# The down products of a fused RWKV-6 and FP4 layer in three one-pass terms, with the chunk's work in another order and three input buffers

## The chip, the cores and the metric

The kernel runs on one core of a Trainium2 chip. The time is the device time of one execution in microseconds (us); before the change three runs took 760.86, 770.0 and 773.11 us, median 770.0. PE is the matmul engine (PEld its weight loads), DVE the vector engine, ACT the scalar engine, POOL the third elementwise engine, SP the engine that issues the DMA.

## The reference

For an input x of 4 x 1024 x 256 the layer is x + attention(norm(x)) + ffn(norm(x)). The attention mixes each token with the one before (five streams with a low-rank correction), projects k, v, r, g, and runs a recurrence with a decaying 64 x 64 state for each of 16 pairs of batch and head. The feed-forward part quantises its inputs and its weights to a grid of 4-bit values in blocks of 16:

```python
    gate = fp4_linear(x, w_gate)
    y = fp4_linear(x, w_up)
    h = jax.nn.silu(gate) * y
    return fp4_linear(h, w_down)      # 704 -> 256; quantises h and w_down first
```

`fp4_linear(x, w)` scales each block by its largest magnitude / 6, rounds to the grid 0, 0.5, 1, 1.5, 2, 3, 4, 6, scales back and multiplies. All is float32.

## The kernel before

The 1024 tokens are cut into 8 chunks (`step`) of 128; a chunk holds all 4 batches. Each engine has its own list of instructions in a fixed order, written out by hand as `front(step)`, `levels(step)` and, once, `finish`; semaphores tie the lists together. DVE, ACT and POOL run chunks 2 to 6 as a loop, PE has all chunks written out.

`front(step)` computes the mixes and projections of a chunk and, between them, finishes the chunk before (`prev`). `levels(step)` builds the attention matrix of 128 tokens in seven doublings (`level` 0 to 6 on PE, line 413 and for the last lines 396 and 403; after each one `rescale` on DVE, line 1052, multiplies queries and keys by decays, and `keep_level` or `keep_block` stores the block). `recurrence` (lines 459, 463) then applies matrix and state. `finish` ends the last chunk, with no next one to overlap.

The feed-forward part of a chunk has 4 rows of 128 tokens (one per batch, b = 0 to 3), each in two halves (u = 0 to 7):

- `gate_up(u)` on PE (line 358): 12 products of 128 x 128 by 352 columns into `gu`. The operands are split into a high and a low part of type F32R, and three terms (hi hi, hi lo, lo hi) are summed. A product of F32R takes one pass and is one record in the trace; a float32 product leaves two records, of two passes each.
- `silu(u)` on ACT (line 711), `ffn_product(u)` on DVE (line 1000), then for a whole row `ffn_scale` (lines 1007, 1009, 898), `hidden_abs` on ACT (line 719), `ffn_round` (lines 902, 904) on DVE, `scale_hidden` on POOL (line 1278).
- `hidden_transposes(b)` on PE (line 370): six transposes into `ft`, five of 128 columns and one of 64. They wait for POOL and for `add_down(b - 1)`, since the result of `down` lies in the same buffer.
- `hidden(b)` on ACT (lines 731, 732) copies `ft` to `hxt`; `down(b)` on PE (line 377) multiplies it, as plain float32, with the weights `wdn`: six products with 256 columns, the last with 64 rows instead of 128. `add_down(b)` on DVE (line 1029) adds the result to the sum `fo`.

In `prev`'s part of `front` rows 1 and 2 are transposed and multiplied, row 0 is transposed at the end of `levels`, row 3 in the next `levels`. `fo` starts as ACT's copy of the input chunk `xl` (line 820), after which `xl` is loaded again. The sum of the chunk's attention (`add_attention`, line 1103) and of row 3 goes to the buffer `ot` and from there to memory.

```python
            def down(step, b):
                pe.wait_ge(s_hxt, before(step, 4) + b + 1)
                for t in range(KT):
                    w = P if t < KT - 1 else REST
                    mm = pe.matmul(dn, hxt[0:w, t, :], wdn[0:w, t, :], start=(t == 0), stop=(t == KT - 1))
                mm.then_inc(s_dn, 1)

            def ffn_round(step, b):
                v.wait_ge(s_habs, before(step, 4) + b + 1)
                round_to_grid(row_blocks(b), blocked(hmg[:])).then_inc(s_hqn, 1)
```

## Time and profile before

| | |
|---|---|
| runs | 760.86, 770.0, 773.11 us |
| profiled execution | 768.44 us, its span 766.6 us |
| mean granted PE clock | 0.957 |
| busy PE / DVE / ACT / POOL | 645.3 / 572.0 / 299.9 / 270.5 us |
| shares of the span | 84% / 75% / 39% / 35% |
| shares of the chain that ended last | PE 46%, DVE 24%, issue 14%, POOL 6%, ACT 6% |
| down products, line 377 | 98.7 us busy in 384 records |

The span is the time from the first to the last instruction. Busy time is the union of an engine's instructions. A matmul's own duration is longer than its distance to the next, because they overlap; distances of starts tell the rate. An idle time is shown in square brackets before the instruction that ended it, with what released it.

### The profile page before, as it was taken

How to read it: one execution, taken by the hardware profiler on the slowest of the kernel's cores; microseconds unless marked ns; L12 is line 12 of the kernel's file. 1: busy time of each engine (PE TensorE's matmuls, PEld its weight loads, DVE VectorE, ACT ScalarE, POOL GpSimd, SP SyncE). 2: the span in 40 equal slices, each digit the busy share in tenths (PEclk: the TensorE clock that was granted, in tenths of full speed). 3: DMA queues.
4: the chain of work that ended last, by engine and by line, in shares of the span. 5: the costliest groups of instructions: out<-in, count | busy, mean ns of one | idle time of the engine just before them, and what ended most of it. 6: DMA issues, size and time to landing. Idle time of an engine off the chain costs nothing.

```text
span 766.6 us, 16990 instructions
## 1 busy us (share of the span) xinstructions
PE 645.3 (84%) x7002; PEld 473.5 (62%) x7002; DVE 572.0 (75%) x925; ACT 299.9 (39%) x492; POOL 270.5 (35%) x166
## 2 busy tenths in 40 slices
PE   0386769898998989898998989898898989899876
PEld 0143657467856667567756677467766577567754
DVE  1799775787878786887767787787767787778743
ACT  1134045442625335433525236342625335342411
POOL 2466214531363314531362314531353313631140
PEclk9978679999999999999999999999999999999998
DMA  6100000000000000000000000000000000000000
GB/s 197 59 0 28 2 2 1 1 27 3 29 1 0 29 28 3 1 28 3 29 0 1 29 2 29 1 27 3 29 0 1 28 3 29 1 1 3 29 1 27
DMA packets 14080, 13.74 MB, mean 18 GB/s; under 512 B 2048, under 2 KB 13760, under 8 KB 14016
## 3 DMA queue, kind: packets, MB, share of 16 engines
q1 hardware_dynamic: 14016, 12.76, 5.2%
q8 instruction: 55, 0.90, 0.5%
q14 instruction: 9, 0.07, 0.0%
HBM read 8.56 MB, written 4.19 MB: 17 GB/s over the span
## 4 chain that ended last, share of the span: by engine, by line
PE 46%; DVE 24%; issue 14%; POOL 6%; ACT 6%; SPq 2%; DMA 1%; DVEq 0%; ACTq 0%; POOLq 0%
PE ft L377 11%; PE gu L358 10%; DVE xx L986 5%; PE pair L413 4%; POOL xx L1272 3%; PE pair L344 3%; PE pair L492 3%; PE ft L370 3%; DVE hsc L1007 2%; PE pair L459 2%; PE pair L463 2%; DVE hv L1000 2%; DVE dt L1036 2%; POOL xv L1253 2%; PE pair L333 1%
## 5 line engine op out<-in xcount | busy, mean ns | idle before, releaser
L358 PE MATMUL gu<-wgu_hi,xqt_hi 128*128 128x352 f32 x256 | 91.3, 357 | 21.7 <-DVE hv L1000 20.5
L1278 POOL TENSOR_TENSOR raw<-hv,hsc 128x704 f32<-128x704 f32 x32 | 44.4, 1387 | 181.5 <-DVE hv L904 181.5
L377 PE MATMUL ft<-wdn,raw 128*128 128x256 f32 (+1 forms) x384 | 98.7, 400 | 4.5 <-ACT raw L732 4.4
L1272 POOL TENSOR_TENSOR xx<-xx,xnt 128x1024 f32<-128x1024 f32 x32 | 70.2, 2194 | 87.1 <-DVE xx L986 87.1
L344 PE MATMUL pair<-xx,wproj 128*128 128x512 f32 x192 | 91.2, 620 | 4.5 <-POOL xx L1272 4.5
L986 DVE SCALAR_TENSOR_TENSOR xx<-pair,vec,dxt 128x512 f32<-128x512 f32 x80 | 55.5, 744 | 52.3 <-PE pair L333 52.3
L377 PEld LDWEIGHTS ft<-wdn,raw 128*128 128x128 f32 (+1 forms) x384 | 70.0, 194 | 27.3 <-issue 14.3
L358 PE MATMUL gu<-wgu_lo,xqt_hi 128*128 128x352 f32 x256 | 84.0, 328 | 0.0
L358 PE MATMUL gu<-wgu_hi,xqt_lo 128*128 128x352 f32 x256 | 84.0, 328 | 0.0
L711 ACT ACTIVATE sg<-gu 128x352 f32<-128x352 f32 x64 | 29.6, 462 | 138.1 <-PE gu L358 138.0
L1052 DVE TENSOR_TENSOR rk_all<-rk_all,dt 128x1024 f32<-128x1024 f32 x56 | 73.1, 1305 | 10.5 <-PE pair L403 6.9
L413 PE MATMUL pair<-rk_all 64*64 64x32 f32 x3072 | 56.1, 223 | 20.2 <-DVE bon L1197 11.5
L344 PEld LDWEIGHTS pair<-xx,wproj 128*128 128x128 f32 x192 | 35.9, 197 | 59.4 <-issue 59.4
L358 PEld LDWEIGHTS gu<-wgu_hi,xqt_hi 128*128 128x128 f32 x256 | 49.4, 193 | 33.5 <-DVE hv L1000 25.0
L413 PEld LDWEIGHTS pair<-rk_all 64*64 64x64 f32 x3072 | 51.0, 138 | 29.7 <-issue 17.8
L358 PEld LDWEIGHTS gu<-wgu_lo,xqt_hi 128*128 128x128 f32 x256 | 49.5, 193 | 0.2
L1000 DVE TENSOR_TENSOR hv<-gu,sg 128x352 f32<-128x352 f32 x64 | 33.4, 522 | 21.4 <-ACT sg L711 21.4
L358 PEld LDWEIGHTS gu<-wgu_hi,xqt_lo 128*128 128x128 f32 x256 | 49.4, 193 | 0.0
L719 ACT ACTIVATE hmg<-hv 128x704 bf16<-128x704 f32 x32 | 25.3, 791 | 54.2 <-DVE hv L898 54.2
L731 ACT COPY raw<-ft 128x640 f32<-128x640 f32 x32 | 22.1, 692 | 60.0 <-PE ft L370 59.8
L1260 POOL TENSOR_TENSOR dxt<-xnt 128x1024 f32<-128x1024 f32 x8 | 15.2, 1894 | 73.6 <-ACT xnt L644 73.6
L370 PE MATMUL ft<-consts,raw 128*128 128x128 f32 x192 | 28.5, 286 | 14.9 <-POOL raw L1278 13.6
(147 smaller groups left out, 1335.8 us busy)
## 6 DMA issues: line engine op xcount, KB each, us to landing
xl<-in_x SPq DMA_DIRECT2D x8, 512.0 KB, 3.7
out<-raw SPq DMA_DIRECT2D x8, 512.0 KB, 2.8
raw<-in_w_gu SPq DMA_DIRECT2D x1, 1408.0 KB, 9.8
wproj<-in_w_proj SPq DMA_DIRECT2D x1, 1280.0 KB, 6.8
raw<-in_w_dn SPq DMA_DIRECT2D x1, 704.0 KB, 10.1
wblora<-in_b_lora SPq DMA_DIRECT2D x10, 32.0 KB, 1.7
walora<-in_w_lora SPq DMA_DIRECT2D x1, 160.0 KB, 2.9
wtdb<-in_td_b SPq DMA_DIRECT2D x2, 64.0 KB, 2.2
```

The costliest lines, as they stand in the source:

```text
L344: mm = pe.matmul(to[:, h * N:(h + 1) * N], wproj[:, w, k, h * P:(h + 1) * P], xx[:, f, k, :], start=(k == 0), stop=(k == HALVES - 1))
L358: mm = pe.matmul(gu[:, part * 512:part * 512 + HI], xs[:, k, b * L:(b + 1) * L], ws[:, k, c0:c0 + HI], start=(n == 0), stop=(n == len(term ...
L370: tr = pe.transpose(ft[0:w, t * P:(t + 1) * P], hx[:, b % 2, t * P:t * P + w], ident_sb)
L377: mm = pe.matmul(dn, hxt[0:w, t, :], wdn[0:w, t, :], start=(t == 0), stop=(t == KT - 1))
L413: mm = pe.matmul(to[half, c0:c0 + HS // 2].rearrange("p (n m) -> p n m", m=m), kk[rows, hb, half], odd, start=True, stop=True)
L711: act.activation(sg[:, u % 2, :], gu[:, 0:HI], ACT.Silu).then_inc(s_sg, 1)
L719: act.activation(blocked(hmg[:]), row_blocks(b), ACT.Abs, scale=HALF_STEP).then_inc(s_habs, 1)
L986: ins = v.scalar_tensor_tensor(xx[:, f, h, :], src[:, h * N:(h + 1) * N], lam, dxt[:, h, :], ALU.add, ALU.mult)
L1000: v.tensor_tensor(hidden_blocks(u), blocked(gu[:, 512:512 + HI]), blocked(sg[:, u % 2, :]), ALU.mult).then_inc(s_hm, 1)
L1052: v.tensor_tensor(odd_even, odd_even, bcast(over, m), ALU.mult).then_inc(s_up, 1)
L1272: pool.tensor_tensor(x3, x3, xnt0, ALU.add).then_inc(s_xx, 1)
L1278: pool.tensor_tensor(blocked(hx[:, b % 2, :]), row_blocks(b), bcast(hsc[:, b % 2, 0, :], BLOCK), ALU.mult).then_inc(s_hx, 1)
```

## The change

- `down`: the high part of the transposed row (`hxt_hi`, ACT's copy, now of type F32R), its low part (`hxt_lo`, the new `hidden_low` on DVE, two subtractions from `ft` of 640 and of 128 columns), and the weights in a high and a low part, give 18 F32R products where 6 float32 products stood.
- three buffers for the input chunk; the sum is built in `xl` itself, so ACT's copies to `fo` and to `vlow` go.
- another order on every engine: row 0 is transposed after `recurrence` instead of at the end of `levels`; `down(0)`, `down(1)`, `down(2)` stand behind the `gate_up` beside them and not ahead; `down(3)` and the `gate_up` of `levels` move by a level; `gate_up(3)` is split around `level` 6; the statistics of the next chunk (`head_stats`, `head_rstd`, `head_xn`) move from `levels` to `front`; `y_scale` on POOL stands directly behind `y_centre`.
- the last rescaling multiplies 512 instead of 1024 elements on DVE (`last_queries`), its other half is eight small multiplications on ACT (`last_keys`).
- `recurrence` does all state products first; the product of `near` takes 64 rows instead of 128.
- the loops of DVE, ACT and POOL are written out.

Cut to its core (moves on ACT and POOL and the first chunk's part are left out):

```diff
+XBUFS = 3
...
-                    sp.wait_ge(s_xn, before(step))
-                sp.dma_start(xl[:], x_v[step]).then_inc(s_xl, 16)
+                if step >= XBUFS:
+                    sp.wait_ge(s_att, through(step - XBUFS))
+                    sp.wait_ge(s_xn, through(step - XBUFS))
+                sp.dma_start(xl[:, step % XBUFS], x_v[step]).then_inc(s_xl[step % XBUFS], 16)
...
+            def gate(step, u):
...
-                                       start=(n == 0), stop=(n == len(terms) - 1))
-                mm.then_inc(s_gu, 1)
+                ffn_part(u, 0).then_inc(s_gate, 1)
+            def up(u):
+                ffn_part(u, 1).then_inc(s_gu, 1)
+            def gate_up(step, u):
+                gate(step, u)
+                up(u)
...
             def down(step, b):
-                pe.wait_ge(s_hxt, before(step, 4) + b + 1)
-                for t in range(KT):
+                pe.wait_ge(s_hlo, before(step, 4) + b + 1)
+                terms = [(hxt_hi, ws, t) for t in range(KT) for ws in (wdn_hi, wdn_lo)] + [(hxt_lo, wdn_hi, t) for t in range(KT)]
+                for n, (hs, ws, t) in enumerate(terms):
                     w = P if t < KT - 1 else REST
-                    mm = pe.matmul(dn, hxt[0:w, t, :], wdn[0:w, t, :], start=(t == 0), stop=(t == KT - 1))
+                    mm = pe.matmul(dn, hs[0:w, t, :], ws[0:w, t, :], start=(n == 0), stop=(n == len(terms) - 1))
                 mm.then_inc(s_dn, 1)
...
-                pe.wait_ge(s_keep, through(step, KEPT))
                 pe.wait_ge(s_up, through(step, 7))
+                pe.wait_ge(s_keep, before(step, KEPT) + 2)
                 if later(step):
                     pe.wait_ge(s_state, before(step))
                 for hb in range(HBS):
-                    if hb == HBS // 2 and more:
-                        head_transposes(step + 1)
+                    for t in (slice(0, HS), slice(HS, L)):
+                        pe.matmul(pair[0][t, hb * P:(hb + 1) * P], rr[:, hb, t], state[:, hb, :], start=(hb % 4 == 0), stop=False)
+                pe.wait_ge(s_keep, through(step, KEPT))
+                if more:
+                    head_transposes(step + 1)
+                for hb in range(HBS):
                     h, b = hb // B, hb % B
                     to, n = pair[0][:, hb * P:(hb + 1) * P], b * HALVES + h
-                    for t in (slice(0, HS), slice(HS, L)):
-                        pe.matmul(to[t], rr[:, hb, t], state[:, hb, :], start=True, stop=False)
                     for q in range(2):
-                        for t in (slice(0, HS), slice(HS, L)):
-                            keys, values = (far, vv) if t.start else (near, vlow)
-                            mm = pe.matmul(to[t, q * HS:(q + 1) * HS], keys[:, q * HBS + hb, :], values[:, n, q], start=False, stop=(q == 1))
+                        u = q * HBS + hb
+                        pe.matmul(to[0:HS, q * HS:(q + 1) * HS], near[0:HS, u, :], vv[0:HS, n, q], start=False, stop=(hb % 4 == 3 and q == 1))
+                        mm = pe.matmul(to[HS:L, q * HS:(q + 1) * HS], far[:, u, :], vv[:, n, q], start=False, stop=(hb % 4 == 3 and q == 1))
                 mm.then_inc(s_ymm, 1)
...
                     recurrence(prev)
-                    down(prev, 0)
+                    hidden_transposes(prev, 0)
                     pe.wait_ge(s_xnt, through(step))
+                    pe.wait_ge(s_k6, through(prev))
                     for hb in range(HBS):
...
                     pe.wait_ge(s_ktok, through(prev))
                     for hb in range(HBS):
                         h, b = hb // B, hb % B
...
                 if tail:
-                    down(prev, 1)
+                    gate_up(prev, 5)
...
                 pe.wait_ge(s_wxx, through(step))
...
-                    hidden_transposes(prev, 2)
                 pe.wait_ge(s_mix, before(step, 5) + 3)
...
                     y_transposes(prev)
+                    hidden_transposes(prev, 2)
+                    gate_up(prev, 6)
                     down(prev, 2)
-                    gate_up(prev, 6)
                 pe.wait_ge(s_dec, through(step))
...
-                pe.wait_ge(s_g, through(step))
+                if tail:
+                    pe.wait_ge(s_hxt, through(step - 1, 4) - 1)
                 for hb in range(HBS):
                     c0 = 2 * (hb // B)
                     for t in (slice(0, HS), slice(HS, L)):
...
+                pe.wait_ge(s_bon, through(step))
                 if tail:
                     hidden_transposes(step - 1, 3)
                 gate_up(step, 0)
                 level(step, 2)
+                if tail:
+                    down(step - 1, 3)
+                level(step, 3)
                 gate_up(step, 1)
-                level(step, 3)
+                level(step, 4)
                 gate_up(step, 2)
-                level(step, 4)
-                gate_up(step, 3)
                 level(step, 5)
-                if tail:
-                    down(step - 1, 3)
+                gate(step, 3)
                 level(step, 6)
+                up(3)
                 if not tail:
                     weight_transposes(GU_GROUPS)
                     weight_transposes(GU_GROUPS + 1)
                     pe.wait_ge(s_wev, len(weight_groups))
-                hidden_transposes(step, 0)
+                    pe.wait_ge(s_wlo, len(weight_groups))
             pe.wait_ge(s_const, 16 * CONST_LOADS)
...
+            def last_keys(step):
+                act.wait_ge(s_lev, through(step, 7))
+                for hb in range(HBS):
+                    at = DT_AT[HS] + 2 * hb + 1
+                    ins = act.mul(kk[:, hb, 0:HS], kk[:, hb, 0:HS], dt[:, at:at + 1])
+                    if hb < HBS - 1:
+                        ins.then_inc(act_own, act_did.one())
...
+                keep_block(step, 4)
+                silu(step, 2)
+                keep_block(step, 5)
+                silu(step, 3)
                 hidden_abs(step, 0)
-                silu(step, 2)
-                keep_block(step, 4)
-                silu(step, 3)
-                keep_block(step, 5)
                 keep_far(step)
+                last_keys(step)
                 if not tail:
                     weight_copy(GU_GROUPS)
                     weight_copy(GU_GROUPS + 1)
                 if more:
-                    head_xn(step + 1)
+                    head_xnt(step + 1)
                 hidden_abs(step, 1)
-                hidden(step, 0)
-                if more:
-                    head_xnt(step + 1)
             act.wait_ge(s_pinit, 1)
...
+            def hidden_low(step, b):
+                v.wait_ge(s_hxt, before(step, 4) + b + 1)
+                if b or later(step):
+                    v.wait_ge(s_dn, before(step, 4) + b)
+                v.tensor_tensor(hxt_lo[:, 0:KT - 1, :], ft[:, 0:(KT - 1) * P].rearrange("p (t n) -> p t n", n=P),
+                                hxt_hi[:, 0:KT - 1, :].bitcast(F32), ALU.subtract).then_inc(dve_own, dve_did.one())
+                v.tensor_tensor(hxt_lo[0:REST, KT - 1, :], ft[0:REST, (KT - 1) * P:KT * P], hxt_hi[0:REST, KT - 1, :].bitcast(F32),
+                                ALU.subtract).then_inc(s_hlo, 1)
...
+            def last_queries(step):
+                v.wait_ge(s_lev, through(step, 7))
+                v.wait_ge(s_up, before(step, 7) + 6)
+                over = dt[:, DT_AT[HS]:DT_AT[HS] + 2 * HBS].rearrange("p (n two) -> p n two", two=2)[:, :, 0]
+                v.tensor_tensor(rr[:, :, HS:L], rr[:, :, HS:L], bcast(over, HS), ALU.mult).then_inc(s_up, 1)
...
+            def front(step):
+                prev = step - 1
+                y_bonus(prev)
+                hidden_low(prev, 0)
+                shift_mix(step)
+                y_stats(prev)
+                ffn_product(prev, 4)
+                add_down(prev, 0)
+                add_state(prev)
+                if step + 1 < CHUNKS:
+                    head_stats(step + 1)
+                hidden_low(prev, 1)
+                ffn_product(prev, 5)
+                stream(step, W_MIX, 0, pair[0])
+                stream(step, K_MIX, 1, pair[1])
+                add_down(prev, 1)
+                ffn_scale(prev, 2)
+                stream(step, V_MIX, 2, pair[1])
+                ffn_round(prev, 2)
+                head_norm(step)
+                hidden_low(prev, 2)
+                decay_tree(step)
+                gated(prev)
+                add_down(prev, 2)
+                ffn_product(prev, 6)
+                stream(step, R_MIX, 3, pair[1])
+                head_round(step)
+                add_attention(prev)
+                stream(step, G_MIX, 4, pair[0])
+                ffn_product(prev, 7)
+                ffn_scale(prev, 3)
+                products(step)
+                ffn_round(prev, 3)
             def finish(step):
+                hidden_low(step, 0)
                 y_bonus(step)
-                add_down(step, 0)
                 y_stats(step)
                 ffn_product(step, 4)
+                add_down(step, 0)
+                hidden_low(step, 1)
+                ffn_product(step, 5)
                 add_down(step, 1)
-                ffn_product(step, 5)
                 ffn_scale(step, 2)
                 ffn_round(step, 2)
                 ffn_row(step, 3)
+                hidden_low(step, 2)
                 gated(step)
                 add_down(step, 2)
                 add_attention(step)
+                hidden_low(step, 3)
...
+            def levels(step, tail=True):
                 v.wait_ge(s_tree, through(step))
                 rescale(step, 0)
-                v.wait_ge(s_bonmm, through(step))
-                if later(step):
-                    v.wait_ge(s_vb, before(step))
-                v.tensor_copy(bon[:].rearrange("p b (h q) -> p h b q", q=2), pair[0][:].rearrange("p (h b c) -> p h b c", h=HALVES, b=B)[:, :, :, 0:2]).then_inc(s_bon, 1)
+                bonus(step)
+                input_low(step)
+                rescale(step, 1)
                 keep_level(step, 0)
-                rescale(step, 1)
+                if tail:
+                    hidden_low(step - 1, 3)
                 keep_level(step, 1)
                 ffn_product(step, 0)
                 rescale(step, 2)
                 keep_level(step, 2)
+                if tail:
+                    add_down(step - 1, 3)
+                rescale(step, 3)
+                keep_level(step, 3)
                 ffn_product(step, 1)
-                rescale(step, 3)
-                ffn_scale(step, 0)
-                keep_level(step, 3)
+                rescale(step, 4)
+                row_scales(step, 0)
                 ffn_product(step, 2)
-                rescale(step, 4)
+                rescale(step, 5)
+                row_normalise(step, 0)
+                ffn_product(step, 3)
+                last_queries(step)
+                if not tail:
+                    weight_low_down(GU_GROUPS)
+                    weight_low_down(GU_GROUPS + 1)
                 ffn_round(step, 0)
-                if more:
-                    head_stats(step + 1)
-                ffn_product(step, 3)
-                rescale(step, 5)
-                if tail:
-                    add_down(step - 1, 3)
-                rescale(step, 6)
                 ffn_scale(step, 1)
...
+                scale_hidden(prev, 1)
+                y_centre(prev)
+                y_scale(prev)
+                if step + 1 < CHUNKS:
+                    head_rstd(step + 1)
                 add_x_decay(step)
```

DVE at the turn from one chunk to the next, before (names: `hv` the feed-forward row, `hmg` its magnitudes, `yy` the attention's result, `xmt` the first mix, `gnst` its statistics, `fo` the sum):

```order
L902 SCALAR_TENSOR_TENSOR hv<-hmg,hv 128x44x16
L904 SCALAR_TENSOR_TENSOR hv<-hmg,hv 128x44x16
L1080 TENSOR_TENSOR yy<-pair,raw 128x2x4x128
L973 SCALAR_TENSOR_TENSOR xmt<-dxt,vec,xnt 128x512 x2
L1029 TENSOR_TENSOR fo<-ft,fo 128x256
L1088 BN_STATS gnst<-yy 128x6 x16
```

The same place in the change:

```order
L927 SCALAR_TENSOR_TENSOR hv<-hmg,hv 128x44x16
L929 SCALAR_TENSOR_TENSOR hv<-hmg,hv 128x44x16
L1154 TENSOR_TENSOR yy<-pair,raw 128x2x4x128
L993 TENSOR_TENSOR hxt_lo<-ft,hxt_hi 128x640
L995 TENSOR_TENSOR hxt_lo<-ft,hxt_hi 64x128
L1024 SCALAR_TENSOR_TENSOR xmt<-dxt,vec,xnt 128x512 x2
L1162 BN_STATS gnst<-yy 128x6 x16
```

And there, from the last of seven small rows on these statistics:

```order
L964 TENSOR_SCALAR gns<-gns 128x16
L1052 TENSOR_TENSOR hv<-gu,sg 128x22x16
L1086 TENSOR_TENSOR xl<-ft,xl 128x256
L1186 TENSOR_TENSOR state<-pair,state 64x8x64 x2
L1003 BN_STATS lnst<-xl 128x6 x4
```

The low part of row 0 has come in behind `y_bonus`, and the addition of row 0, for which PE's transposes of row 1 wait, has moved behind the statistics and a product.

DVE at the end of `levels`, before (`rk_all` queries and keys, `hsc` the scales of a row):

```order
L1000 TENSOR_TENSOR hv<-gu,sg 128x22x16
L1052 TENSOR_TENSOR rk_all<-rk_all,dt 128x2x16x32
L1052 TENSOR_TENSOR rk_all<-rk_all,dt 128x2x8x64
L1007 TENSOR_REDUCE hsc<-hv 128x44
L1009 RECIPROCAL hsc<-hsc 128x44
```

And in the change:

```order
L1052 TENSOR_TENSOR hv<-gu,sg 128x22x16
L1109 TENSOR_TENSOR rk_all<-rk_all,dt 128x2x16x32
L923 SCALAR_TENSOR_TENSOR hv<-hv,hsc 128x44x16
L1052 TENSOR_TENSOR hv<-gu,sg 128x22x16
L1116 TENSOR_TENSOR rk_all<-rk_all,dt 128x8x64
L927 SCALAR_TENSOR_TENSOR hv<-hmg,hv 128x44x16
```

The product of the last half row now stands between the last two rescalings, and since its PE part ends behind `level` 6, the last rescaling waits for it.

## Rows read from the trace of the kernel before

**Rows 1.** Windows: stretch, length, busy of PE, PEld, DVE, ACT, POOL, PEclk, DMA.
```profile
292.00:378.00 86.00, 77.72 (x858) 57.19 (x856) 67.16 (x111) 37.01 (x63) 31.01 (x18) 0.98 0.04 14
...
374.00:376.00 2.00, 2.00 (x34) 2.00 (x30) 1.14 (x2) 1.78 (x4) 0.00 (x0) 0.50 0.00 0
```

**Rows 2.** Timeline of POOL (start, us, what): shifts of chunks 1, 2 and 7.
```profile
120.35 1.90 POOL L1260 TENSOR_TENSOR dxt<-xnt 128x1024 f32<-128x1024 f32 x1 [13.32 <-ACT xnt L644]
...
206.89 1.90 POOL L1260 TENSOR_TENSOR dxt<-xnt 128x1024 f32<-128x1024 f32 x1 [8.32 <-ACT xnt L644]
...
640.38 1.90 POOL L1260 TENSOR_TENSOR dxt<-xnt 128x1024 f32<-128x1024 f32 x1 [7.50 <-ACT xnt L644]
```

**Rows 3.** Timeline of PE, 300 to 374: idle of over half a microsecond.
```profile
318.50 0.87 PE L370 MATMUL ft<-consts,raw 128*128 128x128 f32 x6 [1.96 <-POOL raw L1278]
...
349.67 1.14 PE L413 MATMUL pair<-rk_all 64*64 64x32 f32 x64 [1.60 <-DVE bon L1197]
...
363.32 0.42 PE L358 MATMUL gu<-wgu_hi,xqt_hi 128*128 128x352 f32 x1 [2.02 <-DVE hv L1000]
...
370.26 0.40 PE L396 MATMUL pair<-rk_all 64*128 64x64 f32 x2 [0.70 <-issue]
...
372.67 0.58 PE L459 MATMUL pair<-state,rk_all 128*64 128x128 f32 x4 [0.58 <-ACT far L684]
```

**Rows 4.** Timeline of PE: a `down` and the `gate_up` behind it.
```profile
321.30 1.25 PE L377 MATMUL ft<-wdn,raw 128*128 128x256 f32 x5
...
321.30 2.32 PE L377 MATMUL ft<-wdn,raw 128*128 128x256 f32 x10
...
323.56 0.29 PEld L377 LDWEIGHTS ft<-wdn,raw 64*128 64x128 f32 x2 [0.33 <-issue]
...
324.18 0.43 PE L358 MATMUL gu<-wgu_hi,xqt_hi 128*128 128x352 f32 x1
324.45 0.32 PE L358 MATMUL gu<-wgu_lo,xqt_hi 128*128 128x352 f32 x1
...
326.05 0.32 PE L358 MATMUL gu<-wgu_hi,xqt_lo 128*128 128x352 f32 x1
```

**Rows 5.** Timeline of PE near the end, at half clock.
```profile
742.48 0.49 PE L358 MATMUL gu<-wgu_lo,xqt_hi 128*128 128x352 f32 x1
...
744.53 0.49 PE L358 MATMUL gu<-wgu_hi,xqt_lo 128*128 128x352 f32 x1
```

**Rows 6.** DVE's groups by shape: count, busy us, mean ns, idle before.
```profile
L904 DVE SCALAR_TENSOR_TENSOR hv<-hmg,hv 128x704 f32<-128x704 bf16 x32 | 28.6, 892 | 1.1
...
L1029 DVE TENSOR_TENSOR fo<-ft,fo 128x256 f32<-128x256 f32 x24 | 10.0, 417 | 4.9 <-PE ft L377 4.9
...
L1174 DVE TENSOR_TENSOR xqt_lo<-gu,xqt_hi 128x1024 fp32r<-128x1024 f32 x8 | 9.8, 1224 | 13.2 <-ACT xqt_hi L650 13.2
```

**Rows 7.** Timeline of DVE and POOL, 297 to 333.
```profile
297.05 2.11 DVE L1088 BATCH_NORM_STATS2 gnst<-yy 128x6 f32<-128x64 f32 x16
...
300.28 0.53 DVE L1000 TENSOR_TENSOR hv<-gu,sg 128x352 f32<-128x352 f32 x1
...
329.53 2.17 POOL L1272 TENSOR_TENSOR xx<-xx,xnt 128x1024 f32<-128x1024 f32 x1 [8.95 <-DVE xx L986]
329.80 2.98 DVE L902 SCALAR_TENSOR_TENSOR xv<-xmg,xv 128x1024 f32<-128x1024 bf16 x1
```

**Rows 8.** Timeline of PE and DVE in `finish`.
```profile
723.51 3.05 PE L377 MATMUL ft<-wdn,raw 128*128 128x256 f32 x12
...
730.27 3.05 PE L377 MATMUL ft<-wdn,raw 128*128 128x256 f32 x12 [0.94 <-ACT raw L732]
...
750.54 4.68 PE L377 MATMUL ft<-wdn,raw 128*128 128x256 f32 x12 [3.50 <-ACT raw L732]
750.71 0.89 DVE L904 SCALAR_TENSOR_TENSOR hv<-hmg,hv 128x704 f32<-128x704 bf16 x1
...
759.96 2.95 PE L377 MATMUL ft<-wdn,raw 128*128 128x256 f32 x12
```

More of the change, by code:

```diff
@@ L295, in _ @@
             load(2)
-            store(0)
-            with sp.Fori(2, CHUNKS - 1) as step:
-                load(step + 1)
-                store(step - 1)
-            store(CHUNKS - 2)
-            store(CHUNKS - 1)
+            for step in range(CHUNKS):
+                if step + XBUFS < CHUNKS:
+                    load(step + XBUFS)
+                store(step)
             sp.wait_ge(s_store, 16 * CHUNKS)
@@ L346, in project, with ffn_part @@
                 return mm
-            def gate_up(step, u):
+            def ffn_part(u, part):
                 b, hh = u // 2, u % 2
+                terms = [(k, xs, ws) for k in range(HALVES) for xs, ws in ((xqt_hi, wgu_hi), (xqt_hi, wgu_lo), (xqt_lo, wgu_hi))]
+                c0 = part * I + hh * HI
+                for n, (k, xs, ws) in enumerate(terms):
+                    mm = pe.matmul(gu[:, part * 512:part * 512 + HI], xs[:, k, b * L:(b + 1) * L], ws[:, k, c0:c0 + HI],
+                                   start=(n == 0), stop=(n == len(terms) - 1))
+                return mm
+            def gate(step, u):
                 if u == 0:
@@ L507, in front @@
                 if tail:
-                    gate_up(prev, 5)
+                    down(prev, 1)
                 pe.wait_ge(s_wxx, through(step))
@@ L815, in front @@
                     silu(prev, 7)
-                act.wait_ge(s_xl, through(step, 16))
-                if later(step):
-                    act.wait_ge(s_att, before(step))
-                act.copy(fo[:], xl[:]).then_inc(s_res, 1)
+                else:
+                    head_xn(step + 1)
                 act.wait_ge(s_rmm, through(step))
@@ L835, in finish @@
             def finish(step):
+                hidden(step, 0)
                 silu(step, 4)
@@ L874, in _ @@
             levels(1)
-            with act.Fori(2, CHUNKS - 1) as step:
+            for step in range(2, CHUNKS - 1):
                 act_did.next_step(step)
@@ new lines, in add_attention, with add_state @@
+                v.tensor_tensor(ot, pair[1][:].rearrange("p (b c) -> p b c", b=B), xl[:, step % XBUFS], ALU.add).then_inc(s_att, 1)
+            def add_state(step):
+                v.wait_ge(s_kv, through(step))
+                v.wait_ge(s_sdec, through(step))
+                for q in range(2):
+                    rows = slice(q * HS, q * HS + HS)
+                    kv = pair[1][rows, :].rearrange("p (n j) -> p n j", j=P)[:, :, q * HS:(q + 1) * HS]
+                    own = state[rows, :, q * HS:(q + 1) * HS]
+                    ins = v.tensor_tensor(own, kv, own, ALU.add)
+                    if q == 0:
+                        ins.then_inc(dve_own, dve_did.one())
+                ins.then_inc(s_state, 1)
@@ L1166, in front, with products @@
+            def products(step):
                 v.wait_ge(s_r, through(step))
@@ L1231, in _ @@
             levels(1)
-            with v.Fori(2, CHUNKS - 1) as step:
+            for step in range(2, CHUNKS - 1):
                 dve_did.next_step(step)
@@ L1237, in _ @@
             front(CHUNKS - 1)
-            levels(CHUNKS - 1, more=False)
+            levels(CHUNKS - 1)
             finish(CHUNKS - 1)
@@ L1353, in _ @@
             head_rstd(0)
-            front(0, tail=False)
-            levels(0, tail=False)
+            first_front(0)
+            levels(0)
             pool_did.next_step(1)
@@ L1358, in _ @@
             levels(1)
-            with pool.Fori(2, CHUNKS - 1) as step:
+            for step in range(2, CHUNKS - 1):
                 pool_did.next_step(step)
@@ L1364, in _ @@
             front(CHUNKS - 1)
-            levels(CHUNKS - 1, more=False)
+            levels(CHUNKS - 1)
             finish(CHUNKS - 1)
```

243 lines of the change are left out of this document (111 added, 132 removed).

## The prediction

> **What bounds the kernel now.** I read the windows by chunk first. In the stretch from 292 to 378 us PE is busy 77.7 of 86.0 us and DVE 67.2 [rows 1]: no engine is full, PE is nearest to it. The shift on POOL, which opens each chunk, starts at 120.35 in chunk 1 and at 640.38 in chunk 7 [rows 2]; six chunks in 520.0 us are 86.7 each. Before them lie 120 us of the first chunk, behind them 126 of chunk 7 and its `finish`.
>
> Then the idle times of PE in that chunk. Five are over half a microsecond: 1.96 before the transposes of row 2, which wait for POOL's scaling, 1.60 before `level` 1, which waits for DVE's `bon`, 2.02 before `gate_up(3)`, which waits for DVE's product of the half row before, 0.70 and 0.58 around the last level [rows 3], 6.9 together. Three more of 0.2 to 0.6, not shown, make it 8.1. So PE's work sets the chunk, and a tenth on top is waiting. The third term is the clock: right behind the last of these waits the granted clock was 0.50, which is 1.2 of 2.4 GHz, from 374 to 376 [rows 1], in the state products of the recurrence.
>
> **The down products.** Today ten full records of a `down` come 0.214 us apart: five end 1.25 us after the start and ten 2.32 [rows 4]. The last weight tile has 64 rows instead of 128; its load stands idle 0.33 us before it starts, and from the first record to the next `gate_up` it is 324.18 - 321.30 = 2.88 us [rows 4]. Ten records are 2.14 of them, two more 0.43, so 0.31 are the price of going from 128 rows to 64 and back.
>
> Now come 18 one-pass products of 256 columns, and they go to 64 rows and back twice, 0.62 us. What one such product costs the trace does not show; the nearest row is one of 352 columns. Its distance is (326.05 - 324.45) / 10 = 0.160 us at full clock [rows 4], and (744.53 - 742.48) / 7 = 0.293 at half clock [rows 5]. The second is 0.83 ns per column; half of that would be 0.147 at full clock, so 0.013 there is not streaming. If all but the streaming goes away, 256 columns cost 0.107. If 0.160 is a floor that has nothing to do with columns (each product also loads 128 weight columns), they cost 0.160. I see no row that decides and take the middle, 0.134: 18 x 0.134 + 0.62 = 3.03, or 0.15 more than now; the ends are 2.55 (0.33 less) and 3.50 (0.62 more). Four rows a chunk: **+0.6 us** (-1.3 to +2.5). That is all on PE's own path.
>
> A page of the Trainium skill gives another result: "TensorE: Matmul & The Clock Gate", section "Back-to-back issue gap", has N/2.4 + 2.5 ns between warm products. By it 352 columns would come 0.149 us apart, and the row says 0.160; 256 columns would cost 0.109, a `down` 2.58. That is close to my lower end, and its time stands among the rivals.
>
> **What DVE pays.** `hidden_low` is two subtractions. From 417 ns for 256 columns and 1224 for 1024 [rows 6] a column is 1.05 ns with 148 ns fixed: 640 columns take 0.82 and 128 columns 0.28, 1.10 a row, 4.4 a chunk. The last rescaling halves, 1.22 to 0.69. DVE goes from 67.2 to about 71 of some 85, so it does not become the bound by its sum; it matters where PE waits for it.
>
> **The new order, wait by wait.** I went through one chunk, letting each instruction start when its engine and its inputs are free.
> - In `levels` 1.60 and 2.02 go: `bon` and the subtraction behind it now come before the second rescaling and PE has a transposition and a `gate_up` to do; `gate_up(3)` has a level more of distance. So do 0.70 and 0.58. New there: the last half-row product (0.52) and `last_queries` (0.69) both stand between the end of `gate_up(3)` and the recurrence, 1.2 us, and about 0.4 in small waits. The 0.9 of the transposes of row 0 moves to `front`, no gain.
> - In `front`, `down(0)` now waits for `hidden_low(0)`, which DVE reaches after the rounding of row 1 (two operations of 0.89), `y_bonus` (1.2) and itself (1.1). That rounding meets POOL's shift. Two SBUF inputs on DVE and a POOL operation do not run together: rounding took 2.98 us where POOL had begun 0.27 us before it for 2.17 [rows 7], against 1.22 for as many elements [rows 6]. I get 1.35 us of PE idle.
> - The transposes of row 1 wait for the addition of row 0, now behind the mix (1.5), the statistics (300.28 - 297.05 = 3.2 [rows 7]), a product and itself: 5.6 us, while PE has about 3.9 of work: 1.75 idle.
> - The transposes of row 2 keep a wait: rounding row 2 now starts with POOL's addition for the same stream, and is held as above; 1.3 instead of 1.96. `down(2)` waits 0.3 for its low part, which is behind the normalisation of the next chunk.
>
> Together 6.3 instead of 8.1: **-1.8 us**. ACT has more than half its time free; its two copies that go gain nothing, nor does the third input buffer, since no idle time of PE above ends with a load. Writing out the loops gains nothing that I can see: chunk 1, written out on all engines already, takes 206.89 - 120.35 = 86.5 [rows 2], as long as the mean. The clock: the fall costs 1 to 2 us in a chunk that has it; with as many waits of 1 to 2 us left I count half as gained, **-0.6 us**.
>
> A chunk: -1.8 + 0.6 - 0.6 = -1.8; chunks 1 to 7, seven times: -12.6.
>
> **`finish` pays.** There is nothing beside it to hide the low parts. (a) `down(1)` starts 730.27 - 723.51 = 6.8 us after the recurrence [rows 8]. In the change the transposes of row 0, `gate_up(4)`, `hidden_low(0)`, `down(0)`, the statistics on DVE and the addition come first, then transposes, copy and low part: 11.5, so +4.7. (b) `down(2)` starts at 750.54, with ACT's copy; its low part must come behind the rounding that ends at 750.71 + 0.89 = 751.6 and takes 1.1: 752.7, +2.2 [rows 8]. (c) `down(3)` follows the output projection at once, at 759.96 [rows 8]; its low part now stands behind `add_attention` (1.2) and takes 1.1, with two changes of engine: +2.5. Sum +9.4, and four downs at +0.15: **+10.0**. The first chunk I count at nothing: 2.4 us of statistics move earlier on DVE, the weights' low parts add about as much behind `level` 6, and the transposes of row 0, 1.5 at half clock, go.
>
> The profiled execution took 768.4 us, the median of the runs is 770.0: 768.4 - 12.6 + 10.0 = 765.8, **766 us**.
>
> **Rivals.** With p for one product, and all else as above, the time is 768.4 - 16.8 + 9.4 + 32 x (18p - 2.26) (28 downs in seven chunks, four at the end; 2.26 is 2.88 less 0.62).
> 1. *The product costs its streaming.* At 0.107 the time is 750, at 0.109 751, a gain of over 2% below 0.114. The rule of the page would give this. For it: the half-clock distance is streaming alone. Against: 0.160 at full clock is not.
> 2. *The waits hide better than I count*, because gaps on DVE move by less than a microsecond: half of the 6.3 us gone is 22 us, 744.
> 3. *The weight load is not hidden.* A product of 256 columns streams for 0.107, and each has a load of 128 columns before it. If what the trace shows for 352 columns is a load's pace, and 256 hide less of it, the products keep the distance of 0.214 that records of 256 columns have now: 18 x 0.214 + 0.62 = 4.47, 32 x 1.59 = 51 us, 804 in all. From p = 0.17 it is slower by over 2%. The same page, "Part 3: Packing small matmuls", says that loads overlap running products only when their row group differs, which speaks against the change; the row at 0.160, with a load for each product, speaks against it in full.
> 4. *Alternating rows in the recurrence.* `near` has 64 rows now, `far` 128; if each of 32 products pays a tenth of a microsecond, as the change of rows does in `down`, 3.2 us a chunk: 766 + 26 = 792.
>
> Chances: forecast (756 to 784, no change) 0.46; rivals 1 and 2 together 0.34, faster; rivals 3 and 4 together 0.20, slower. A difference under 2%, 754.6 to 785.4 against the median, is about what cannot be told from none. The range reaches from 742, a little below rival 2, to 788: outside lie both first rivals at once, and the upper ends of 3 and 4. Without rivals it would be 752 to 780.
>
> **What would show it.** Distance of records in the new down line: 0.13 and a `down` of 3.0 us; 0.11 means rival 1, 0.16 the upper end, over 0.17 rival 3. PE's idle time before the transposes of row 1 (1.7 us, released by DVE), before `down(0)` (1.4), before the first state product (1.2), before the transposes of row 2 (1.3). A chunk of 85 us from shift to shift. From the last recurrence to the end 53 us instead of 43. Distances of `near` and `far` as before. Most easily wrong are p, whose 0.01 us is 5.8 us of time, and the collisions of DVE and POOL, which shift by tenths.

## The result, and the profile after

The changed kernel takes 818.3 us (median of 4 runs, 813.7 to 818.6) against 771.6 of the kernel before beside it: 1.068 times as long, 95% interval 1.055 to 1.080. The forecast was 766, its range 742 to 788. The profiled execution took 818.55 us, 50.1 more than that of before.

| | before | after |
|---|---|---|
| span | 766.6 us | 816.7 us |
| mean granted PE clock | 0.957 | 0.918 |
| busy PE / DVE / ACT / POOL | 645.3 / 572.0 / 299.9 / 270.5 us | 716.9 / 608.0 / 299.1 / 274.1 us |

I read POOL's timeline first, for the shift that opens a chunk, as [rows 2].

```profile
122.25 1.89 POOL L1344 TENSOR_TENSOR dxt<-xnt 128x1024 f32<-128x1024 f32 x1 [2.85 <-ACT xnt L661]
...
663.75 1.89 POOL L1344 TENSOR_TENSOR dxt<-xnt 128x1024 f32<-128x1024 f32 x1 [1.21 <-ACT xnt L661]
```

Six chunks take 541.5 us, 90.25 each where 86.7 was measured before and 84.9 forecast: +21.5. The stretch ahead of them is 1.9 longer, the one behind them 153.0 in place of 126.2.

Is PE waiting? These are its idle times of 0.2 us and more in one chunk, the answer to [rows 3], and under them the window of that chunk (columns as in [rows 1]).

```profile
320.50 0.84 PE L378 MATMUL ft<-consts,raw 128*128 128x128 f32 x6 [0.21 <-DVE xl L1086]
...
327.99 0.38 PE L386 MATMUL ft<-wdn_hi,hxt_hi 128*128 128x256 f32 x1 [0.22 <-DVE hxt_lo L995]
...
333.70 3.67 PE L343 MATMUL pair<-xx,wproj 128*128 128x512 f32 x8 [0.42 <-POOL xx L1356]
...
340.73 0.87 PE L378 MATMUL ft<-consts,raw 128*128 128x128 f32 x6 [1.16 <-POOL raw L1362]
...
368.14 1.14 PE L422 MATMUL pair<-rk_all 64*64 64x32 f32 x64 [0.34 <-DVE rk_all L1109]
...
384.83 0.40 PE L405 MATMUL pair<-rk_all 64*128 64x64 f32 x2 [0.23 <-ACT near L689]
...
388.29 1.97 PE L465 MATMUL pair<-state,rk_all 128*64 128x128 f32 x32 [1.27 <-DVE rk_all L1116]
```

```profile
302.04:392.64 90.60, 86.62 (x902) 64.77 (x901) 72.65 (x118) 37.24 (x69) 31.63 (x19) 0.94 0.04 13
```

It waits less than before, 4.0 of 90.6 us. PE is busy 86.6 us where it was 77.7: the loss is in PE's own instructions. Here is the recurrence on PE's timeline, `near` (64 rows) and `far` (128 rows) in turn. The rows of a product are the partitions that it sums over, the first number in 64*64. "x2" are the two records of one float32 product.

```profile
300.61 0.33 PE L474 MATMUL pair<-vv,near 64*64 64x64 f32 x2
300.86 0.33 PE L475 MATMUL pair<-vv,far 128*64 128x64 f32 x2
301.12 0.32 PE L474 MATMUL pair<-vv,near 64*64 64x64 f32 x2
...
304.35 0.47 PE L474 MATMUL pair<-vv,near 64*64 64x64 f32 x2
304.75 0.47 PE L475 MATMUL pair<-vv,far 128*64 128x64 f32 x2
...
311.61 1.54 PE L378 MATMUL ft<-consts,raw 128*128 128x128 f32 x6
```

Starts lie 0.255 us apart at first and 0.40 from 304 on; the 32 products take 11.0 us (300.61 to 311.61). Before, both had 128 rows; four of them stand here, eight records:

```profile
287.90 0.22 PE L463 MATMUL pair<-vlow,near 128*64 128x64 f32 x1
287.93 0.22 PE L463 MATMUL pair<-vv,far 128*64 128x64 f32 x1
...
288.11 0.22 PE L463 MATMUL pair<-vv,far 128*64 128x64 f32 x1
```

Seven distances in 0.21 us: 0.03 for a record, 0.06 for a product, 1.9 us for all 32. So a recurrence is 9.1 us longer. The windows of the changed kernel show that this is the pace and the clock together (PEclk is the third number from the end):

```profile
302.00:304.00 2.00, 2.00 (x17) 1.46 (x18) 1.32 (x1) 0.65 (x1) 1.89 (x1) 0.98 0.00 0
304.00:306.00 2.00, 2.00 (x12) 1.41 (x11) 1.57 (x2) 0.00 (x0) 0.32 (x1) 0.50 0.00 0
...
314.00:316.00 2.00, 2.00 (x15) 2.00 (x14) 1.93 (x4) 2.00 (x9) 0.00 (x0) 0.96 0.00 0
```

In these rows PE reads as fully busy, 2.00 of 2.00, and yet the granted clock falls to 0.50, 1.2 of 2.4 GHz; it is 0.50 in each window from 304 to 314 and 0.96 behind them. A modelled busy time hides the gap between two products; the distance of starts shows it.

Last the new `down`, PE's timeline, the answer to [rows 4]:

```profile
316.34 0.28 PE L386 MATMUL ft<-wdn_hi,hxt_hi 128*128 128x256 f32 x1
316.46 0.28 PE L386 MATMUL ft<-wdn_lo,hxt_hi 128*128 128x256 f32 x1
...
317.40 0.28 PE L386 MATMUL ft<-wdn_lo,hxt_hi 128*128 128x256 f32 x1
317.61 0.38 PE L386 MATMUL ft<-wdn_hi,hxt_hi 64*128 64x256 f32 x1
317.83 0.28 PE L386 MATMUL ft<-wdn_lo,hxt_hi 64*128 64x256 f32 x1
318.04 1.17 PE L386 MATMUL ft<-wdn_hi,hxt_lo 128*128 128x256 f32 x6
319.14 1.15 PE L496 MATMUL pair<-vv,ktok 128*64 128x64 f32 x32
```

Nine distances in 1.06 us are 0.118 each; the three around the 64-row products are 0.21, 0.22 and 0.21. The middle one has no change of rows in it. The weight loads (PEld) show where it comes from:

```profile
317.29 0.19 PEld L386 LDWEIGHTS ft<-wdn_lo,hxt_hi 128*128 128x128 f32 x1
317.61 0.18 PEld L386 LDWEIGHTS ft<-wdn_hi,hxt_hi 64*128 64x128 f32 x1
```

The load at 317.29 starts 0.11 us ahead of its product (317.40), that of the first 64-row product at 317.61, with its product. So a change lengthens two distances, the one to it and the next. A `down` takes 319.14 - 316.34 = 2.80 us, not more than the 2.88 of before.

### The profile page after: what moved, and what is told of

Read it like the earlier page. It is cut to its first block and busy times, and to the rows that moved or that the text cites. A ratio compares the mean times of both kernels' runs of the same rounds, so it can differ in the third digit from the quotient of the medians.

```text
span 816.7 us, 16952 instructions
## 1 busy us (share of the span) xinstructions
PE 716.9 (88%) x7194; PEld 536.1 (66%) x7194; DVE 608.0 (74%) x992; ACT 299.1 (37%) x540; POOL 274.1 (34%) x165
## 5 line engine op out<-in xcount | busy, mean ns | idle before, releaser
L1356 POOL TENSOR_TENSOR xx<-xx,xnt 128x1024 f32<-128x1024 f32 x32 | 80.6, 2520 | 89.0 <-DVE xx L1037 89.0
L352 PE MATMUL gu<-wgu_hi,xqt_hi 128*128 128x352 f32 x256 | 95.7, 374 | 4.2 <-DVE hv L1052 4.2
L352 PE MATMUL gu<-wgu_lo,xqt_hi 128*128 128x352 f32 x256 | 85.8, 335 | 0.0
L1109 DVE TENSOR_TENSOR rk_all<-rk_all,dt 128x1024 f32<-128x1024 f32 x48 | 58.9, 1227 | 25.1 <-PE pair L422 24.8
L758 ACT CAST hxt_hi<-ft 128x640 fp32r<-128x640 f32 x32 | 22.2, 693 | 148.0 <-PE ft L378 148.0
L386 PE MATMUL ft<-wdn_hi,hxt_hi 128*128 128x256 f32 x192 | 56.4, 321 | 10.1 <-DVE hxt_lo L995 9.7
L1376 POOL TENSOR_TENSOR gns<-gns,expo 128x16 f32<-128x16 f32 x8 | 23.3, 2911 | 95.1 <-DVE gns L964 95.1
L386 PEld LDWEIGHTS ft<-wdn_hi,hxt_hi 128*128 128x128 f32 x192 | 37.7, 196 | 23.3 <-DVE hxt_lo L995 17.8
L475 PE MATMUL pair<-vv,far 128*64 128x64 f32 x256 | 50.5, 289 | 0.0
L386 PE MATMUL ft<-wdn_lo,hxt_hi 128*128 128x256 f32 x192 | 50.2, 289 | 0.0
```

Source lines behind the costliest of these rows:

```text
L352: mm = pe.matmul(gu[:, part * 512:part * 512 + HI], xs[:, k, b * L:(b + 1) * L], ws[:, k, c0:c0 + HI], start=(n == 0), stop=(n == len(term ...
L386: mm = pe.matmul(dn, hs[0:w, t, :], ws[0:w, t, :], start=(n == 0), stop=(n == len(terms) - 1))
L475: mm = pe.matmul(to[HS:L, q * HS:(q + 1) * HS], far[:, u, :], vv[:, n, q], start=False, stop=(hb % 4 == 3 and q == 1))
L1109: v.tensor_tensor(odd_even, odd_even, bcast(over, m), ALU.mult).then_inc(s_up, 1)
L1356: pool.tensor_tensor(x3, x3, xnt0, ALU.add).then_inc(s_xx, 1)
L1376: pool.tensor_tensor(gns[:, 3, :], gns[:, 1, :], expo[:], ALU.pow).then_inc(pool_own, pool_did.one())
```

## The experiments

Theory A: the change between 64 and 128 rows from product to product holds PE up. Rival B: the new order does, all state products first, and the sums of four heads started and stopped as one group. Rival C: a product of 64 rows is slow by itself. Medians are of several runs, ratios against the kernel before on the same chip. Numbers 4, 6, 7 and 8 ran on another chip than the other numbers: there the kernel before takes 772.6 us, elsewhere 769, and a difference between the two groups is uncertain by these 3 us.

**1. `near` at 128 rows again**, all else as in the change; ACT's copy `vlow`, which this needs, is back too.

```diff
-  pe.matmul(to[0:HS, ...], near[0:HS, u, :], vv[0:HS, n, q], ...)
+  pe.matmul(to[0:HS, ...], near[:, u, :], vlow[:, n, q], ...)
```

> Only the rows of near go back to 128 (with the zero-filled copy vlow as before); order, three-term down and buffers stay as in the change. Theory A, the change of 64 and 128 rows from product to product is what costs: the 32 products, 11.0 us in the changed kernel (300.61 to 311.61), return to 64 records at 0.03 us, 1.9 us; 9.1 us a recurrence, eight of them: 818 - 73 = 745 us, and the clock no longer falls there. Rival C, a product of 64 rows is slow by itself: the same 745. Rival B, the slow pace comes from the new order (all state products first, one accumulation group per four heads): 818, distances of 0.25 us stay.

763.4 us, ratio 0.990 (0.987 to 0.993): 55 us less than the change, B is out. PE's timeline has `near` records 0.058 us apart again (five distances in 0.29 us), with one of `far` between them. It also shows why the time is not 745; under it the window of one chunk:

```profile
284.12 1.97 PE L466 MATMUL pair<-state,rk_all 128*64 128x128 f32 x32 [1.62 <-DVE rk_all L1118]
...
287.21 0.22 PE L475 MATMUL pair<-vlow,near 128*64 128x64 f32 x1
...
287.50 0.22 PE L475 MATMUL pair<-vlow,near 128*64 128x64 f32 x1
...
289.06 0.87 PE L379 MATMUL ft<-consts,raw 128*128 128x128 f32 x6
...
294.16 0.39 PE L387 MATMUL ft<-wdn_hi,hxt_hi 128*128 128x256 f32 x1 [1.43 <-DVE hxt_lo L997]
...
299.52 0.85 PE L379 MATMUL ft<-consts,raw 128*128 128x128 f32 x6 [1.29 <-DVE xl L1088]
...
319.75 0.87 PE L379 MATMUL ft<-consts,raw 128*128 128x128 f32 x6 [1.15 <-POOL raw L1364]
```

```profile
288.48:371.65 83.17, 76.68 (x907) 57.61 (x904) 72.47 (x118) 38.15 (x70) 31.64 (x18) 1.00 0.04 14
```

The waits before `down(0)` and before the transposes of row 1, which the slow recurrence had covered, are back: 2.5 of the 9.1 us. Such a chunk takes 83.2 us, 6.5 of them waiting.

**2. All `near` products first, then all `far`**, with 64 and 128 rows: one change of rows in place of 31.

```diff
-  for hb in range(HBS):          # near and far in turn
+  for hb in range(HBS): ...      # the 16 near products
+  for hb in range(HBS): ...      # the 16 far products
```

> near keeps 64 rows, but all 16 near products come first and then all 16 far products: one change of rows in place of 31. A: about 2.2 us for the 32 products, 747 us. C: the 16 near products keep 0.25 us, the 16 far ones go to 0.06: 5.1 us, 818 - 47 = 771. B: 818.

767.5 us, ratio 0.997 (0.995 to 1.000). B is out again, but the time alone lies nearer to C's 771 than to A's 747. The trace decides: both halves are slower than A had them, and alike, so C is out and A stays:

```profile
286.70 2.08 PE L474 MATMUL pair<-vv,near 64*64 64x64 f32 x32
288.71 2.08 PE L480 MATMUL pair<-vv,far 128*64 128x64 f32 x32
290.72 0.87 PE L378 MATMUL ft<-consts,raw 128*128 128x128 f32 x6
```

16 products in 2.01 us are 0.126 each, with 64 rows or with 128, against 0.06 in turn in number 1. `near` writes partitions 0 to 63 of the result, `far` 64 to 127: in turn, two products run beside each other; in a row in the same half, they do not. An estimate from [rows 4] bears this out: a float32 record of 256 columns takes 0.214, so one of 64 takes 0.054; here records start 0.063 apart, in number 1 0.029, less than one of them takes. That splits the 0.255 us of the change: 0.126 is a product with nothing beside it, 0.13 the change of rows.

**3. The kernel before with 64 rows for `near` alone.**

```diff
-  keys, values = (far, vv) if t.start else (near, vlow)
+  keys, rows = (far, slice(0, P)) if t.start else (near, slice(0, HS))
```

> The kernel before with one part alone: near takes 64 rows, in its old place among the state products. A: 32 products each 0.254 - 0.06 = 0.19 us longer are 6.2 us a recurrence, 9 where the clock falls as well: 768 + 50 to 72 = 818 to 840. C: half of it, 16 x 0.19 x 8 = 25 us, 793. B: no change, 768.

844.1 us, ratio 1.097 (1.091 to 1.103), a little over A's upper end: the old order runs nearly the whole recurrence at half clock (0.53 and 0.50 in the windows from 304 to 316).

```profile
304.77 0.47 PE L463 MATMUL pair<-vv,near 64*64 64x64 f32 x2
305.18 0.47 PE L463 MATMUL pair<-vv,far 128*64 128x64 f32 x2
```

One part of the change, put alone into the kernel before, makes it slower by more than the whole change does.

**4. Is it the number of rows, or which rows?** `far` takes its rows 64 to 127 only, so the kernel leaves out half of its sum.

```diff
-  pe.matmul(to[HS:L, ...], far[:, u, :], vv[:, n, q], ...)
+  pe.matmul(to[HS:L, ...], far[HS:P, u, :], vv[HS:P, n, q], ...)
```

> As the change, but far takes only its rows 64 to 127 (the lower half of far is left out): all 32 products have 64 rows, and still go from one half of the rows to the other each time. H, it is the change of the number of rows that holds the next product up: 32 products in about 2 us, 765 in all, as near128. Rival I, any change of rows does: 0.25 us a product as in the change, 818.

765.7 us in one run: H.

```profile
288.31 0.22 PE L474 MATMUL pair<-vv,near 64*64 64x64 f32 x1
288.31 0.22 PE L475 MATMUL pair<-vv,far 64*64 64x64 f32 x1
...
289.12 0.22 PE L474 MATMUL pair<-vv,near 64*64 64x64 f32 x1
```

14 pairs of records in 0.81 us, 0.058 a pair: going from one half of the rows to the other costs nothing as long as their number stays. The Trainium skill, "TensorEngine Tiling (Array Packing)", section "Key Properties", says that changing the tiling mode, not the tile alone, drains TensorE. This run and the change agree with it, 0.06 and 0.255 us a product.

**5. The grouped kernel with `down` in six float32 products**: reordering and buffers without the three terms.

```diff
-  terms = [(hxt_hi, ws, t) for t in range(KT) for ws in (wdn_hi, wdn_lo)] + [(hxt_lo, wdn_hi, t) for t in range(KT)]
+  terms = [(hxt_hi, wdn_hi, t) for t in range(KT)]     # plain float32; hidden_low is gone
```

> As the grouped kernel, but down is again six float32 products on a float32 copy; the low parts of hidden rows and of the down weights go. If A holds and the three-term down is nearly neutral, as 2.80 us of it at full clock against 2.88 before say: chunks +0.1 us a row, DVE's 1.1 us a row free, finish about 5 us shorter since no down waits for a low part there: 747 - 2 = 745, within 1% of the grouped kernel. Rival D, the low parts cost more than their sum because DVE is what PE waits for: over 2% faster than the grouped kernel, under 732. Rival E, the three-term form is what shortens the chunk: over 2% slower, above 762.

739.6 us, ratio 0.960 (0.956 to 0.964), 28 us or 3.6% under the grouped kernel: rival D by its 2%, though not by its 732, which counted from 747. The three terms are not neutral, though within PE they should be. Its profiled execution, used below, is the slowest of its five, 745.8 us.

**6. The same with `near` at 128 rows.**

> near at 128 rows (vlow) and down as six float32 products: the new order and the three buffers alone. Against the grouped kernel with float32 down (739.6) the 32 products of the recurrence shrink from 4.0 to 2.0 us. If PE's path still sets the chunk: 8 x 2.0 = 16 us less, 724. If what PE then waits for is DVE (row 0's sum before the transposes of row 1), it is given back: 740. I expect half, 732.

746.9 us, ratio 0.966 (0.959 to 0.973): no gain, where I had expected 732. One row of PE's timeline of each, first of number 5, then of this one:

```profile
295.21 0.85 PE L376 MATMUL ft<-consts,raw 128*128 128x128 f32 x6 [0.21 <-DVE xl L1063]
```

```profile
296.46 0.84 PE L377 MATMUL ft<-consts,raw 128*128 128x128 f32 x6 [2.22 <-DVE xl L1060]
```

The 2.0 us that the recurrence saves come back as a wait for DVE at the next step; an undisturbed chunk is 81.8 us in both. Three chunks of this one have a granted clock of 0.96 or 0.98 and are 1.7 to 3.0 longer; why stays open.

**7. Float32 products, but DVE computes the low parts and `down` waits for them.**

> As near128_float_down, but DVE computes the low parts of the hidden rows (1.1 us a row) and down waits for them, without using them: float32 products, so the split costs its DVE work and its wait alone. Theory F, the three-term form loses by DVE's work and the wait for it, not by its products (2.80 us against 2.88): within 1% of the near128 kernel, 756 to 771. Rival G, the products lose (18 loads, four changes of rows, more at half clock): within 1% of near128_float_down, about 732.

759.3 us, ratio 0.984 (0.979 to 0.990). Of the 16.5 us between numbers 6 and 1, 12.4 come from DVE's work and the wait, measured on one chip: theory F. The other 4 are left for the products, but they lie between two chips and are not clear of noise. `down(0)` waits 1.42 here as in number 1, a chunk takes 83.3 us as there, and the stretch behind the last shift is 136.6 us, against 129.3 in number 6 and 141.2 in number 1.

**8. The last tile of `down` filled up to 128 rows** (three-term form, `near` at 128).

```diff
-  mm = pe.matmul(dn, hs[0:w, t, :], ws[0:w, t, :], ...)
+  mm = pe.matmul(dn, hs[:, t, :], ws[:, t, :], ...)     # rows 64 to 127 of the last tile are zero
```

> As the near128 kernel (763), but the last weight tile of down is filled with zeros to 128 rows, so that no product of down changes the rows: 18 x 0.119 = 2.14 us in place of 2.80. On PE's path that is 32 x 0.6 = 20 us, 743 (theory G); where DVE is what the next step waits for (theory F), only finish and rows 2 and 3 gain, 8 to 12 us, 751 to 755.

753.1 us, ratio 0.974 (0.969 to 0.980), 10 less than number 1, as F has it. The products stand 0.12 apart now, but for the first and the last distance of 0.22; a `down` takes 295.91 - 293.56 = 2.35:

```profile
293.56 0.39 PE L386 MATMUL ft<-wdn_hi,hxt_hi 128*128 128x256 f32 x1 [1.43 <-DVE hxt_lo L996]
...
295.10 0.88 PE L386 MATMUL ft<-wdn_hi,hxt_lo 128*128 128x256 f32 x6
295.91 1.15 PE L496 MATMUL pair<-vv,ktok 128*64 128x64 f32 x32
...
298.91 1.30 PE L379 MATMUL ft<-consts,raw 128*128 128x128 f32 x5 [1.85 <-DVE xl L1087]
```

The wait behind row 0 grew from 1.29 to 1.85: that row's share is given back.

**9. The same filling with float32 products** (number 5 with a full last tile).

> As grouped_float_down (739.6), with the last weight tile of down filled with zeros to 128 rows: twelve records at 0.214 us, 2.57 in place of 2.88. If the change of rows costs in a float32 down what the trace of before suggests (0.31 us): 32 x 0.31 = 10 us at most, 730; row 0's share is given back, since PE waits for DVE behind it, so about 732. If the 0.31 us is not the change of rows: 740.

736.7 us, ratio 0.959 (0.952 to 0.967): the lowest median, but 3 us under number 5 and not 8, and the two intervals overlap. A chunk lost 0.4 us.

**10. The last chunk's order**, on top of number 9: row 0 transposed ahead of the recurrence, its `down` directly behind it, product 6 ahead of the scaling of row 2.

```diff
+  if not more: hidden_transposes(step, 0)      # at the end of levels
   recurrence(step, more=False)
-  hidden_transposes(step, 0); gate_up(step, 4); down(step, 0)
+  down(step, 0); gate_up(step, 4)
```

> As float_padded, and for the last chunk alone row 0 is transposed at the end of levels, its down stands right behind the recurrence, DVE adds it ahead of the statistics, and DVE's product 6 and ACT's silu 6 go ahead of the scaling of row 2. down(1) had come 11.5 us after the recurrence in place of 6.8, and PE waits 3.48 us before the last gate_up: together 6 to 8 us less than float_padded, about 725. If finish hangs on other waits, on DVE or POOL behind them: no change.

739.7 us, ratio 0.964 (0.956 to 0.971): no gain, a miss. PE's timeline:

```profile
688.90 1.54 PE L376 MATMUL ft<-consts,raw 128*128 128x128 f32 x6 [4.46 <-POOL raw L1331]
...
712.56 0.43 PE L350 MATMUL gu<-wgu_hi,xqt_hi 128*128 128x352 f32 x1 [0.68 <-DVE hv L1030]
...
718.92 1.54 PE L376 MATMUL ft<-consts,raw 128*128 128x128 f32 x6 [4.17 <-POOL raw L1331]
```

The wait of 3.47 in number 9 is down to 0.68, and returns as 4.17 for POOL's scaling of row 2, where number 9 has none. The transposes of row 0 now wait 4.46 for POOL's scaling of that row, with the recurrence queued behind them.

**11. The kernel before with a full last tile**; for this the copy `hxt` gets a buffer of its own.

> The kernel before with the last tile of down at 128 rows and nothing else: 32 x 0.31 = 10 us, 758 to 760, if all of it lies on PE's path; the waits that come behind a down there (1.96 us for POOL before the transposes of row 2, 1.60 for DVE) take some back: 762. If the 0.31 us is not the change of rows: 770.

761.3 us, ratio 0.989 (0.980 to 0.997), as expected.

## Why the prediction was wrong

**The step that failed is the fourth rival's price.** I saw the alternation, priced it at "a tenth of a microsecond, as the change of rows does in `down`", 3.2 us a chunk, and gave it part of 0.20. It is 9.1 us a recurrence, 7.0 net a chunk against number 1. Three things make the difference. The change itself is 0.13 us (number 2), not far from the 0.31 for two in [rows 4]: 0.9 us more for 32. But I took the product beside it as unharmed: in turn, `near` and `far` run beside each other at 0.06, and with different rows that is lost, another 0.06 each or 2.1 us. Together 0.19 a product, 6.2 us a recurrence. Then the granted clock falls inside that stretch, and the pace goes to 0.40: 2.9 us more, a term that the rival did not have at all. Even at its own price the rival stood at 792, outside the range that ended at 788. The rows that would have told were in the trace of before (eight records in 0.21 us), and I had read the recurrence only for its clock.

**Without it, the forecast stands.** Number 1, which differs from the change in this alone, takes 763.4; forecast 766. That it comes so close is partly luck: in the profiles the six chunks from shift to shift lost 20.2 us where 10.8 were forecast, the stretch behind the last shift grew by 15.0 where 8.2 were forecast, and the one ahead by 1.4. Term by term:

- *The product*, 0.134 forecast, is 0.118; the row changes, 0.62 forecast, are 2.80 - 18 x 0.118 = 0.68, of which filling the tile takes 0.45 away (number 8). A `down` is 0.08 shorter in place of 0.15 longer. The Trainium skill's N/2.4 + 2.5 ns ("TensorE: Matmul & The Clock Gate", "Back-to-back issue gap") gives 0.109; that section has it for isolated products and says that in a stream each with its load both set the distance, which the prediction passed over. The measured 0.118 decides. Rival 3 is out for the chunk: with a load before each product in the same rows, 0.118 is not 0.214. Its own sum was wrong, though: 761 + 51 is 812, not 804.
- *DVE's price*, 0.82 + 0.28 us a row, is 0.83 + 0.27 in the group of `hidden_low`: 35.3 us in all. That DVE's busy time grew by about as much, 36.0, is chance: the rounding of the hidden rows grew by 17.9, the rescalings lost 8.7 and the quantising of the input 8.6.
- *The waits*, 6.3 forecast for a chunk: in the window of number 1 they are 1.27 before the first state product (1.2 forecast; 1.62 in the chunk before), 1.43 before `down(0)` (1.35), 1.29 before the transposes of row 1 (1.75), 1.15 before those of row 2 (1.3), and some small ones, 83.2 - 76.7 = 6.5 together. (Before, a sixth wait was over half a microsecond, 0.57 for POOL at 310.74; the prediction has it among the smaller ones.) In the changed kernel the slow recurrence hides the second and third.
- *The chunk* is 83.3 in number 1 where 84.9 was forecast. The granted clock is 1.00 in four of the six chunks and 0.98 in two, so more than the half that I counted is back; about 1 us of PE's work I cannot name.
- *`finish`*: PE's timeline of the changed kernel, from the end of the recurrence to `down(1)`, answers to [rows 8]: 11.7 us, 11.5 forecast.

```profile
761.13 1.54 PE L378 MATMUL ft<-consts,raw 128*128 128x128 f32 x6
...
772.79 0.58 PE L386 MATMUL ft<-wdn_hi,hxt_hi 128*128 128x256 f32 x1 [1.98 <-DVE hxt_lo L995]
```

From the recurrence to the end number 1 takes 762.8 - 704.1 = 58.7 us, 53 forecast, 43 before. PE waits 2.30 us for the sum of row 0 before the transposes of row 1, and 1.99 for the low part before `down(1)`; the granted clock is 0.50 behind these waits, and `down(1)` and half of the `gate_up` behind it run at that pace. Before, it was 1.00 in the 16 us behind the recurrence. Of number 1, windows:

```profile
715.00:719.00 4.00, 2.35 (x10) 2.21 (x10) 1.01 (x2) 0.55 (x2) 3.92 (x3) 0.50 0.00 0
719.00:723.00 4.00, 4.00 (x13) 3.24 (x13) 0.00 (x0) 0.00 (x0) 0.05 (x1) 0.50 0.00 0
```

So the three terms lose where the forecast had put their cost, on DVE and in `finish`, not on PE: 16.5 us between numbers 6 and 1, 12.4 of them DVE's work and the wait for it (number 7). Between numbers 5 and 2 it is 28; that the two pairs differ goes with the granted clock (0.961 and 0.950 against 0.953 and 0.950 in the profiles of 5, 2, 6 and 1), and was not followed further. The reordering itself gains 3 to 4% (numbers 6 and 5). The prediction had named the sign to look for, "distances of `near` and `far` as before"; they were not, and it missed because the price of one rival was copied from a place where products do not run beside each other.

## What to carry to other kernels

Before giving a product fewer rows, look at which products run beside it: half the rows saved nothing, since a product took 0.126 us with 64 or 128 rows, while each switch of their number cost 0.13 us and the overlap of the two column halves. Group products by their number of rows, or fill with zeros. And price a new pattern by the distance of starts in the place where it goes, not by busy time and not by another place's switch.

A split that is free on the engine that computes can still lose on the engine that makes the parts. The best version found keeps the new order and the buffers, groups `near` and `far`, fills the last `down` tile and leaves `down` in float32: 736.7 us, 4% under the kernel before; that the filling adds to number 5 is not clear of noise.

## What the runs showed of the hardware that was not expected

- Products into different halves of the result's partitions run beside each other: 0.06 us in turn, 0.126 in a row.
- Changing between 64 and 128 rows costs 0.13 us at full clock in the recurrence, and 0.45 to 0.68 for the four of a `down` (number 8; sum of the distances), where the weight load behind a change starts with its product and not ahead of it; changing which 64 rows costs nothing measurable.
- A stretch that reads as fully busy lost the clock, 0.98 to 0.50, while starts lay 0.255 us apart. In number 1, at 0.06 a product, it kept it (1.00). That the pace is the cause was not separated from what else differs there.
